# Layer 1's dense products in two-part one-pass float32, two groups at a time

### Which function is being tuned?

```python
def _layer(h, edge_feats, src, dst, deg, iso, Wn, Ws, Wi, num_nodes):
    msg = (h[src] + edge_feats) @ Wn.T
    agg = jax.ops.segment_sum(msg, dst, num_segments=num_nodes)
    agg = agg / jnp.maximum(deg, 1.0)[:, None]
    self_msg = jnp.where(iso[:, None], h @ Wi.T, h @ Ws.T)
    x = agg + self_msg
    return jnp.where(x >= 0, x, RRELU_SLOPE * x)
...
h = _layer(node_feats, edge_feats, src, dst, deg, iso, Wn0, Ws0, Wi0, num_nodes)
h = _layer(h, edge_feats, src, dst, deg, iso, Wn1, Ws1, Wi1, num_nodes)
...
x = _layernorm(x + h)
```

### What does the change do?

For layer 1 the split of h - x into three bf16 parts is joined by a split into two float32 parts: the upper bits (a mask clears the last 12) and the rest. They are stored as float32 rows (`h_halves_rows`), and loaded into `h_halves` where `h_parts` and part of `feats` lay; the gathers still read the three bf16 parts. The counts of a pair of groups are widened from bf16 to float32r side by side, 2 x 136 columns, in three slots that lie over the degrees; the degrees go out to DRAM and come back per trio. VectorE widens the first group of each pair, and ScalarE the second in two pieces of three, VectorE in the third. Group 40 becomes dense too: 32 groups dense, 17 by windows.

```diff
     KEEPABLE = [g for g in range(3 * STEPS) if g % 3 != 2]
-    KEPT = [g for g in KEEPABLE if g not in (40,)]
+    KEPT = KEEPABLE
+    PAIRS = [(KEPT[i], KEPT[i + 1]) for i in range(0, len(KEPT), 2)]
...
+    SLOTS = 3
+    LEAD = 2
+    PIECES = [(i, c) for i in range(len(PAIRS)) for c in range(CUTS)]
...
     PIECES1, BUILDS1 = plan_layer1(
-        [(LATE.index(KEPT[i]) if KEPT[i] in LATE else None, c == CUTS - 1) for i, c in PIECES],
-        len(LATE), 2 * GC, len(ORDER1) - GW, 2 * CUTS, GC, 3)
+        [(LATE.index(PAIRS[i][1]) if PAIRS[i][1] in LATE else None, c == CUTS - 1) for i, c in PIECES],
+        len(LATE), 2 * GC, len(ORDER1) - 2 * GW, CUTS + 3, GC, 3)
+
+    ON_ACT = [s % 3 != 2 for s in range(len(PIECES))]
...
+        h_halves = nc.alloc_sbuf_tensor_at("h_halves", [P, TILES, 2, D], f32r, offset=parts_at)
...
+        wide = nc.alloc_sbuf_tensor_at("wide", [P, SLOTS, CUT, 2, WIDE], f32r, offset=sums_at + 4 * COLS)
...
+            def store_halves(u):
+
+                c = slice(0, real(u) * D)
+                rows_now = h_halves_rows[trio_cols(u), :]
+                sp.wait_ge(high_made, u + 1)
+                sp.dma_start(by_tile(rows_now[:, 0:D]), by_row(h_high[:, c])).then_inc(halves_stored, 16)
+                sp.wait_ge(low_made, u + 1)
+                sp.dma_start(by_tile(rows_now[:, D:]), by_row(h_low[:, c])).then_inc(halves_stored, 16)
...
             def load_parts(i):
                 r = slice(P + P * CUT * i, P + P * CUT * (i + 1))
                 sp.wait_ge(group_multiplied, len(USED))
-                sp.wait_ge(parts_stored, 16 * min(-(-r.stop // TRIO), TRIOS))
-                sp.dma_start(h_parts[:, CUT * i:CUT * (i + 1), :, :].rearrange("p t k d -> p t (k d)"),
-                             by_tile(h_parts_rows[r, :])).then_inc(parts_loaded[i], 16)
+                if i >= UNDER_PARTS:
+                    sp.wait_ge(window_summed, WINDOWS)
+                sp.wait_ge(halves_stored, 32 * min(-(-r.stop // TRIO), TRIOS))
+                sp.dma_start(h_halves[:, CUT * i:CUT * (i + 1), :, :].rearrange("p t k d -> p t (k d)").bitcast(f32),
+                             by_tile(h_halves_rows[r, :])).then_inc(parts_loaded[i], 16)
...
+                nc.vector.tensor_single_scalar(h_high[:, c].bitcast(i32), h_diff[:, c].bitcast(i32), -4096,
+                                               ALU.bitwise_and).then_inc(high_made, 1)
+                dve.wait_ge(high_made, u + 1)
+                nc.vector.tensor_tensor(h_low[:, c], h_diff[:, c], h_high[:, c],
+                                        ALU.subtract).then_inc(low_made, 1)
...
+            def widen(s):
+
+                i, cut = PIECES[s]
+                if s >= SLOTS:
+                    dve.wait_ge(cut_multiplied, s - SLOTS + 1)
+                for h in range(2):
+                    if h and ON_ACT[s]:
+                        continue
...
+                    nc.vector.tensor_copy(widened(s, h), narrow(s, h)).then_inc(widened_by_dve, 1)
...
                 if j >= len(USED) + 2:
-                    act.wait_ge(cut_multiplied, LAST_PIECE[KEPT.index(JOBS[j - 2])] + 1)
+                    last = LAST_PIECE[JOBS[j - 2]]
+                    act.wait_ge(widened_by_act, MADE_ACT[last])
+                    act.wait_ge(widened_by_dve, MADE_DVE[last])
...
+                nc.scalar.copy(widened(s, 1), narrow(s, 1)).then_inc(widened_by_act, 1)
...
             def multiply_piece(s):
                 i, cut = PIECES[s]
-                j = JOBS.index(KEPT[i])
-                if s in LOAD_OF:
-                    pe.wait_ge(counts_loaded[cut], 16 * (LOAD_OF[s] // CUTS + 1))
-                elif cut == 0:
-                    pe.wait_ge(piece_kept, 2 * GC * (j + 1))
+                pe.wait_ge(widened_by_dve, MADE_DVE[s])
+                pe.wait_ge(widened_by_act, MADE_ACT[s])
...
-                multiply(RING if s in LOAD_OF else buffer_of(j), dense_bank(len(USED) + i),
-                         CUT * cut, CUT * (cut + 1)).then_inc(cut_multiplied, 1)
+                for t in range(CUT):
+                    for k in range(2):
+                        last = nc.tensor.matmul(
+                            pair_bank(i), h_halves[:, CUT * cut + t, k, :],
+                            wide[:, s % SLOTS, t, :, :].rearrange("p h w -> p (h w)"),
+                            start=(cut == 0 and t == 0 and k == 0), stop=(cut == CUTS - 1 and t == CUT - 1 and k == 1))
+                last.then_inc(cut_multiplied, 1)
```

More of the change, by code:

```diff
@@ L50, in plan_layer1 @@
         target = first + max(0, (len(order) - first) * k // beats)
-        while pos < min(target, len(order)):
+        while pos < min(target, len(order)) and (k == 0 or pos < upto[-1] + 2):
             p, last = order[pos]
@@ L74, in gnn_resnorm_kernel @@
     f32, i32 = mybir.dt.float32, mybir.dt.int32
+    f32r = mybir.dt.float32r
     bf16, f16 = mybir.dt.bfloat16, mybir.dt.float16
@@ L153, in gnn_resnorm_kernel @@
     GATHER_OF = {n: r for r, n in enumerate(GATHERED)}
[L157 to L161, removed]
-    PIECES1, BUILDS1 = plan_layer1(
-        [(LATE.index(KEPT[i]) if KEPT[i] in LATE else None, c == CUTS - 1) for i, c in PIECES],
-        len(LATE), 2 * GC, len(ORDER1) - GW, 2 * CUTS, GC, 3)
+    SLOTS = 3
+    LEAD = 2
+    PIECES = [(i, c) for i in range(len(PAIRS)) for c in range(CUTS)]
+    LAST_PIECE = {g: CUTS * (i + 1) - 1 for i, pair in enumerate(PAIRS) for g in pair}
+    assert all(pair[0] in USED for pair in PAIRS)
+    LOADED = [(s, h) for s, (i, c) in enumerate(PIECES) for h in range(2) if PAIRS[i][h] in USED]
+    LOAD_OF = {piece: l for l, piece in enumerate(LOADED)}
+    PIECES1, BUILDS1 = plan_layer1(
+        [(LATE.index(PAIRS[i][1]) if PAIRS[i][1] in LATE else None, c == CUTS - 1) for i, c in PIECES],
+        len(LATE), 2 * GC, len(ORDER1) - 2 * GW, CUTS + 3, GC, 3)
+    ON_ACT = [s % 3 != 2 for s in range(len(PIECES))]
+    MADE_ACT = [sum(ON_ACT[:s + 1]) for s in range(len(PIECES))]
+    MADE_DVE = [2 * (s + 1) - MADE_ACT[s] for s in range(len(PIECES))]
     BUILDS1 = [[len(USED) * GC + n for n in now] for now in BUILDS1]
     assert len(PIECES1) <= len(ORDER1) + 1
-    PIECES1 += [len(PIECES)] * (len(ORDER1) + 1 - len(PIECES1))
+    PIECES1 += [len(PIECES)] * (len(ORDER1) + 2 - len(PIECES1))
+    WIDENED1 = []
+    for k in range(len(ORDER1) + 1):
+        built = GC * (len(USED) + 2) + sum(len(now) for now in BUILDS1[:k + 1])
+        ready = [s for s, (i, c) in enumerate(PIECES)
+                 if PAIRS[i][1] in LATE and GC * (JOBS.index(PAIRS[i][1]) + 1) > built]
+        WIDENED1.append(min([PIECES1[k + 1] + LEAD, len(PIECES)] + ready))
+    assert all(done >= PIECES1[k + 1] for k, done in enumerate(WIDENED1))
     COUNTS = 2 * GC * len(JOBS)
@@ L185, in gnn_resnorm_kernel @@
         beat = sum(g < 3 * u + 3 for g, j in ORDER1)
-        pieces = max([LAST_PIECE[i] + 1 for i, g in enumerate(KEPT) if g < 3 * u + 3])
+        pieces = max([LAST_PIECE[g] + 1 for g in KEPT if g < 3 * u + 3])
         beat = max(beat, next(k for k, q in enumerate(PIECES1) if q >= pieces))
@@ L198, in gnn_resnorm_kernel @@
     assert len(STAGE) == TRIOS * (len(SLOW) + len(LATER))
+    LAST_PART = {STAGE[key]: key[2] for key in STAGE if key[:2] == (0, "last_part")}
+    LOAD_X = [max(READY[0][u] - 4, LAST_PART[u - 1] + 1 if u else 0) for u in range(TRIOS)]
     BEATS = [max(READY[0][-1] + 6, len(BUILDS)), READY[1][-1] + 5]
@@ L213, in gnn_resnorm_kernel @@
     counts_kept = nc.dram_tensor("counts_kept", (len(KEEPABLE), P, TILES * SPAN), bf16, kind="Internal").ap()
+    h_halves_rows = nc.dram_tensor("h_halves_rows", (P + TILES * P, 2 * D), f32, kind="Internal").ap()
+    deg_cols = nc.dram_tensor("deg_cols", (P, COLS), f32, kind="Internal").ap()
     h_cols = nc.dram_tensor("h_cols", (P, COLS), f32, kind="Internal").ap()
@@ L225, in gnn_resnorm_kernel @@
         SUM, DEG = range(2)
+        sums_at = -(-nc.sbuf_base // 32) * 32
         sums = sb("sums", [P, 2, COLS])
+        parts_at = -(-nc.sbuf_base // 32) * 32
         h_parts = sb("h_parts", [P, TILES, PARTS, D], bf16)
+        feats = sb("feats", [P, FEATS * SUB, D])
+        feats_rest = sb("feats_rest", [P, 2 * SUB, D])
+        h_halves = nc.alloc_sbuf_tensor_at("h_halves", [P, TILES, 2, D], f32r, offset=parts_at)
+        assert parts_at + 8 * TILES * D <= nc.sbuf_base
+        UNDER_PARTS = PARTS * TILES // (2 * CUT * 2)
+        assert 8 * CUT * UNDER_PARTS <= 2 * PARTS * TILES
+        wide = nc.alloc_sbuf_tensor_at("wide", [P, SLOTS, CUT, 2, WIDE], f32r, offset=sums_at + 4 * COLS)
+        assert SLOTS * CUT * 2 * WIDE <= COLS
         counts = sb("counts", [P, BUFFERS, TILES, SPAN], bf16)
@@ L258, in gnn_resnorm_kernel @@
         rows = sb("rows", [P, ROWS * SUB, PARTS * D], bf16)
-        feats = sb("feats", [P, FEATS * SUB, D])
-        feats_rest = sb("feats_rest", [P, 2 * SUB, D])
         onehot = sb("onehot", [P, HOT * SUB, W])
@@ L282, in gnn_resnorm_kernel @@
```

(140 more changed lines are left out.)

### What does the profiler show before the change?

How to read it: one execution, slowest core, us unless ns; L and a number is a source line. 1 busy time by engine, 2 the same in 40 slices (tenths; PEclk the granted TensorE clock), 3 DMA queues, 4 the chain that set the end, 5 groups by cost and what they waited for, 6 DMA issues and landing times.

```text
span 1070.3 us, 38440 instructions
## 1 busy us (share of the span) xinstructions
PE 942.5 (88%) x14592; PEld 880.3 (82%) x14592; DVE 696.6 (65%) x2388; ACT 534.1 (50%) x1143; POOL 756.2 (71%) x757
## 2 busy tenths in 40 slices
PE   1599899989899798998979987989899989999994
PEld 0499888978799687888878877989889989999994
DVE  8868776876778767887677782355455545554334
ACT  7456565655566555765656661353245525533200
POOL 8367767777777777777777671777767767767671
PEclk9999999999999989999999977999999999999998
DMA  9467777877788758877877777767656856676772
GB/s 306 158 214 248 256 252 240 264 259 233 244 283 277 255 169 268 285 241 255 261 220 230 242 243 241 238 172 218 177 157 171 236 157 168 170 222 168 206 217 60
DMA packets 141368, 237.75 MB, mean 222 GB/s; under 512 B 20050, under 2 KB 101308, under 8 KB 138620
## 3 DMA queue, kind: packets, MB, share of 16 engines
q1 hardware_dynamic: 80832, 144.35, 41.2%
q0 software_dynamic: 35584, 72.92, 25.1%
q10 hardware_dynamic: 24764, 17.95, 5.4%
HBM read 182.71 MB, written 52.43 MB: 220 GB/s over the span
## 4 chain that ended last, share of the span: by engine, by line
PE 45%; POOL 8%; issue 6%; DVE 4%; DMA 3%; ACT 3%; ACTq 2%; SPq 1%; DVEq 0%; POOLq 0%
PE ps_dense L1341 16%; PE ps_count L1341 11%; POOL rows L577 8%; PE ps_count L1329 6%; PE ps_win L1280 6%; PE ps_self L1399 3%; DMA rows<-x_parts_rows,idx 2%; ACT counts L1127 2%; PE ps_node L1412 2%; DMA h_parts<-h_parts_rows 1%; DVE h_rest L926 1%; SPq L498 1%; ACTq L1102 1%; PE ps_win L1287 1%; PE ps_count L1333 1%
## 5 line engine op out<-in xcount | busy, mean ns | idle before, releaser
L1127 ACT CAST counts<-ps_count 128x294 f32 x992 | 456.8, 502 | 346.0 <-PE ps_count L1329 207.4
L577 POOL DMA_INDIRECT rows<-x_parts_rows,idx x442 | 446.8, 1011 | 158.1 <-issue 125.0
L1341 PE MATMUL ps_dense<-counts,h_parts 128*128 128x136 bf16 x5292 | 450.3, 226 | 11.4 <-DVE sums L825 7.2
L1341 PEld LDWEIGHTS ps_dense<-counts,h_parts 128*128 128x128 bf16 x5292 | 350.6, 99 | 44.8 <-issue 9.2
L577 POOL DMA_INDIRECT rows<-h_parts_rows,idx x286 | 279.3, 977 | 127.6 <-issue 86.0
L1329 PE MATMUL ps_count<-is_code,is_lane 128*128 128x294 bf16 x992 | 285.5, 312 | 31.9 <-ACT counts L1127 27.2
L1280 PE MATMUL ps_win<-onehot,feats 128*128 128x40 f32 (+1 forms) x1564 | 253.4, 241 | 33.7 <-DMA rows<-x_parts_rows,idx 13.3
L1280 PEld LDWEIGHTS ps_win<-onehot,feats 128*128 128x128 f32 (+1 forms) x1564 | 212.7, 163 | 40.1 <-issue 25.5
L790 DVE TENSOR_SCALAR is_lane<-column,lane 128x128 bf16<-128x128 bf16 x496 | 138.4, 279 | 99.9 <-PE ps_count L1333 91.4
L792 DVE TENSOR_SCALAR is_code<-codes,code 128x637 bf16<-128x637 f16 x496 | 198.6, 400 | 0.0
L1280 PE MATMUL ps_win<-onehot,rows 128*128 128x40 bf16 (+1 forms) x2224 | 150.4, 187 | 2.3 <-DVE sums L803 2.3
(11 more groups left out here) (99 smaller groups left out, 790.6 us busy)
## 6 DMA issues: line engine op xcount, KB each, us to landing
feats<-in_edges_dram SPq DMA_DIRECT2D x196, 256.0 KB
counts_kept<-counts SPq DMA_DIRECT2D x20, 1764.0 KB
counts<-counts_kept SPq DMA_DIRECT2D x140, 252.0 KB
rows<-x_parts_rows,idx POOLq DMA_INDIRECT x442
x_parts_rows<-h_parts SPq DMA_DIRECT2D x7, 672.0 KB, 8.0
h_parts<-h_parts_rows SPq DMA_DIRECT2D x7, 672.0 KB, 8.7
h_parts_rows<-row_parts ACTq DMA_DIRECT2D x16, 288.0 KB
rows<-h_parts_rows,idx POOLq DMA_INDIRECT x286
```

What stands on the lines that cost most here:

```text
L577: nc.gpsimd.indirect_dma_start(rows[:, SUB * slot + c, :], None, table[:, :], bass.IndirectOffsetOnAxis(ap=indices[:, c:c + 1], axis=0)).t ...
L1127: nc.scalar.copy(counts[:, buffer_of(j), :, at(offset + first, count)], ps_count[:, COUNT_BANK[q], 0:count * TILES].rearrange("p (r t) -> ...
L1341: last = nc.tensor.matmul(bank, h_parts[:, t, k, :], counts[:, b, t, 0:WIDE], start=(t == 0 and k == 0), stop=(t == TILES - 1 and k == PAR ...
```

### What were the times without the change?

| what | value |
|---|---|
| time, median of 3 | 1076.71 us (1076.17 to 1077.2) |
| span of the profiled execution | 1070.3 us |
| busy over the span: TensorE, VectorE, ScalarE, GpSimd | 942.5, 696.6, 534.1, 756.2 us |
| busy from 650 to 1070 us: the same four | 383.92, 204.73, 148.83, 279.32 us |
| mean granted TensorE clock | 0.962 of full speed |

### Did it help?

The edit cost 11.7% of the run time.

| what | before | after |
|---|---|---|
| time, median | 1076.44 us (1074.82 to 1077.2, 4 runs) | 1204.43 us (1198.27 to 1208.19, 4 runs) |
| ratio | | 1.1165, 95% interval 1.1119 to 1.1211 |
| profiled execution: its time and its span | span 1070.3 us | 1208.19 us, span 1206.3 us |
| mean granted TensorE clock | 0.962 | 0.895 |

What follows compares the result with a forecast made beforehand. TensorE and GpSimd were taken to bind layer 1 together, with GpSimd setting the end after the change. 667 + 346 + 22 us of tail gave 1035 us of span; plus 6 and 2, 1043 us, range 1022 to 1070.

Steps and rivals of the forecast that it cites:

- They fit, but lengthen waits: Layer 1: 224 widening copies, 97 us on VectorE and 79 us on ScalarE, fit engines busy 205 and 149 of 420 us.
- the sum: Whole kernel: 667 + 346 + 22 us of tail = 1035 us of span, plus 6 us to measured time, plus 2.
- TensorE then no longer sets the end; GpSimd does: Layer 1: GpSimd's 270 gathers at 1.25 to 1.30 us each set the end, 337 to 351 us instead of 383.
- 118 ns and 185 us: Layer 1 on TensorE: time per 272-column matmul and for all 1568, 84 us less than the bf16 ones.
- I add 2 to 5 us, mostly where the layers meet: Layer 0: two more VectorE passes per trio and stores add 2 to 5 us, mostly where the layers meet.
- The strongest way to the other side: Layer 1: float32 weights don't load under the stream, matmuls take 180 ns or more, widened-count waits bring 1085 us; slower 0.15.
- The 6 us from the span to the measured time: End of the forecast: 6 us added to the 1035 us of span to get the measured time.

### Why was the prediction wrong?

The forecast was 1043 us, faster; it measured 1204.43 us, 128 us slower. The main cause is the hand-off that the widening creates between VectorE and TensorE in layer 1: TensorE waits for each widened count, and a copy waits for a slot that TensorE has finished with. With TensorE multiplying a constant slot and both waits gone, all 224 copies and 1568 float32 matmuls kept and the dense sums left out of the result, the kernel took 1107.04 us: 97 of the 128 us hang on the hand-off. With only ScalarE's square root moved ahead of its copy of the next trio's self products, it took 1138.98 us (ratio 1.0586, 1.0529 to 1.0644), 65 us less than the changed kernel: VectorE had stood, once per trio, in front of that root, with the widening behind it. In the kernel before, with no widening, the same move gave 11.6 us, so some 54 of the 65 us need the hand-off. Both together gave 1092.41 us, 112 us less than the changed kernel.

- **"They fit, but lengthen waits" was the step that failed.** It weighed the copies, 97 us on VectorE and 79 us on ScalarE, against the room on these engines, and gave the lengthened waits no term in the sum. The sizes were right: 101.2 and 73.8 us. With every copy cut to one element, on top of the two edits above, the time fell by 5 us only, to 1087.00 us, which is within the spread of the runs. What counted was where a copy stands in VectorE's order. Before, TensorE's dense pieces needed from VectorE nothing but a free accumulator; VectorE's 59.6 us in front of the root, between 700 and 1045 us, were largely covered, as the 11.6 us show. Afterwards each piece needs a copy issued at most two pieces ahead. VectorE's wait closes a ring through ScalarE (root behind the copy of the self products) and TensorE (self products behind the dense pieces): from 700 to 1170 us VectorE waited 96.2 us for the root, and TensorE 80.4 us for widened counts. The Trainium skill's page "TensorE: Matmul & The Clock Gate" (section "Architectural detail: the array is 16× 32×32, not 1× 128×128") says that ScalarE and VectorE take their instructions strictly in order. The trace agrees: in the pause at 921 to 925 us, VectorE had stood 8.01 us in front of the root's result, and the copies that TensorE needed were issued only behind it, 2.6 us after it came.
- **The pauses also cost clock, which the sum left out.** The granted clock fell from 1.00 before a pause to 0.50 after it, and the piece behind it took 3.54 us instead of 1.84. From 700 to 1150 us the granted clock averaged 0.87; in the kernel before, from 700 to 1040 us, 0.99. How much of the 97 us is clock and how much is waiting was not measured apart. The same page of the Trainium skill (section "What's actually happening") calls the throttled clock the default, which activity releases. The 0.50 behind 4.5 us without a matmul agrees with it.
- **"TensorE then no longer sets the end; GpSimd does" did not come.** Gathers kept their 0.946 us, and there were 270, as predicted. But the gathers waited 149.7 us for TensorE's windows, and took 491.2 us from first to last, not 337 to 351. Even without hand-off and with the root ahead they took 385.0 us, against 382.8 us before.
- **The matmul was mis-sized by a tenth.** 118 ns and 185 us were predicted; 14 took 1.84 us at full clock, 131 ns, so 206 us. Against the 269 us of the bf16 matmuls 63 us are saved, not 84, as long as the clock holds. Of this saving next to nothing reached the end, even with the losses above out of the way: with no hand-off, the root ahead and copies of one element, layer 1 took 393.4 us from its first gather to the end, and the kernel before with only the root moved took 396.3 us. In the first of these TensorE still waited 26.9 us for ScalarE's evictions of the counts (12.9 us in the kernel before), and its clock averaged 0.95 from 700 to 1040 us instead of 0.99; why no more of the saving showed was not settled.
- **"I add 2 to 5 us, mostly where the layers meet" was 26 us.** The first gather of layer 1 moved from 665.3 to 691.3 us. Some 10 us of that are the last trio, whose copy of the self products waited 15.30 us for a store that stood in the queue behind six loads of parts; in the kernel before the same copy waited 1.98 us. With the store put ahead of the loads that wait fell to 3.51 us and the gathers began at 681.5 us, yet the kernel took 1206.02 us, with TensorE still waiting for widened counts all through layer 1. The other 16 us are a lag that layer 0 builds up: the same copy for the trio before the last came at 662.58 us instead of 646.08. The two more VectorE passes per trio (0.42 and 0.56 us, 17 trios, some 16 us) would explain it, and so might the stores that the buffers of a trio now wait for; neither was tried by itself.
- **The strongest way to the other side named the waits for widened counts**, but hung them on slow weight loads at 180 ns or more and gave 1085 us. The matmuls were fast; the hand-off did most of it, through the waits and the clock.
- **The 6 us from the span to the measured time were too many.** In every execution that has both numbers they lie some 2 us apart (1208.19 and 1206.3 us in the changed kernel).

### What carries over to other kernels?

Before work is moved to an engine with room, look at what stands ahead of it in that engine's order, and at whose result that waits for: a consumer that had run free is now behind all of it. A wait that costs little (the 59.6 us in front of a square root) becomes the pace of the kernel once the engine that waits feeds the bottleneck. Such a ring can be opened by order alone: one ScalarE instruction moved up in its beat was worth 65 us here.

### What did the runs show of the hardware?

- A one-pass float32 matmul of 128 rows and 272 columns came every 131 ns at full clock (14 in 1.84 us) and about every 250 ns at half clock (14 in 3.54 us); per column at full clock that is 0.48 ns, against 0.43 ns for bf16 with 136 columns (21 in 1.24 us).
- Widening 952 columns from bf16 to 32-bit floats took 0.71 us on VectorE and 0.99 us on ScalarE.
- Six loads of 896 KB each took 10.60 us to issue, and the stores behind them in the queue were issued only after that; ScalarE, which waited for one of these stores (L566, issued at 677.30 us), went on only at 684.31 us.
